# Filling the array: zero-padded score, value and layer-norm matmuls in a two-layer block

### What does this kernel compute?

```python
def _L0_ffn_ref(x, Wq, Wkv, Ws, Wd, Wo):       # H, E, DH = 8, 5, 64
    ...                                        # gates: 3 of 5 experts
    q = jnp.einsum('bthed,bthe->bhtd', q5, sd_g)
    k = jnp.einsum('bthed,bthe->bhtd', k5, ss_g)
    v = jnp.einsum('bthed,bthe->bhtd', v5, ss_g)
    attn = jax.nn.softmax(jnp.einsum('bhid,bhjd->bhij', q * scale, k), axis=-1)
    out = jnp.einsum('bhij,bhjd->bihd', attn, v)
    o5 = jnp.einsum('bthd,dm->bthm', out, Wo).reshape(b, t, H, E, DIM)
    return jnp.einsum('bthem,bthe->btm', o5, md)

x = x + _L0_attn_ref(_layernorm(x, axis=-1), ...)
x = x + _L0_ffn_ref(_layernorm(x, axis=-1), ...)
```

### What does the change do?

Three operands are widened with zeros. The score matmul contracts over 128 rows in place of 64 (rows 64 to 127 of the transposed queries and keys are zeroed once per sequence). The value matmul has 128 stationary columns per key block in place of 65, and so writes 128 PSUM partitions. The layer norm's sums use a 128-column matrix with ones in its first column. To make room, the buffer of exponentials has 8 slots instead of 16, with a wait for the value matmul that read a slot last, and the value tensor and its constant columns are set up after the gates' buffers are released.

```diff
+    sc = np.zeros((128, 128), np.float64)
+    sc[:, 0] = 1.0
+    c["c_sumcol"] = sc.astype(ml_dtypes.bfloat16)
...
-                    PB[0:1, 0:512], onescol_b[:, :], xs[pa][:, :],
+                    PB[:, 0:512], cx.sumcol[:, :], xs[pa][:, :],
...
-                    PB[0:1, 512:1024], onescol_b[:, :], sq[pa][:, :],
+                    PB[:, 512:1024], cx.sumcol[:, :], sq[pa][:, :],
...
-        q_fT = pe(nc.sbuf_tensor(f"qfT{b}", [64, T], BF16))
-        k_fT = pe(nc.sbuf_tensor(f"kfT{b}", [64, T], BF16))
-        vaug = pe(nc.sbuf_tensor(f"vag{b}", [128, NT * 65], BF16))
+        q_fT = pe(nc.sbuf_tensor(f"qfT{b}", [128, T], BF16))
+        k_fT = pe(nc.sbuf_tensor(f"kfT{b}", [128, T], BF16))
...
+        gstack.close()
+        ET = pe(nc.sbuf_tensor(f"ETb{b}", [128, 8 * 512], BF16))
+        cx._et_rd = {}
+        vaug = pe(nc.sbuf_tensor(f"vag{b}", [128, NT * 128], BF16))
+        pr.emit("vector", lambda v: v.memset(q_fT[64:128, :], 0.0))
+        pad_tok = pr.emit("vector", lambda v: v.memset(k_fT[64:128, :], 0.0))
+        cx._pad_tok = pad_tok
+        vz = pr.emit("vector", lambda v: v.memset(vaug[:, :], 0.0))
         vaug_ones = pr.emit("vector", lambda v: v.memset(
-            vaug.ap().rearrange("p (tt j) -> p tt j", j=65)[:, :, 64:65], 1.0))
-        gstack.close()
-        ET = pe(nc.sbuf_tensor(f"ETb{b}", [128, NT * 512], BF16))
+            vaug.ap().rearrange("p (tt j) -> p tt j", j=128)[:, :, 64:65], 1.0),
+            waits=[vz])
...
+                sl = j % 8
...
-                    k_fT[0:64, jj * 128:(jj + 1) * 128],
-                    q_fT[0:64, i2 * 512:(i2 + 1) * 512],
-                    start=True, stop=True))(j, ib, pp), waits=wl)
+                    k_fT[:, jj * 128:(jj + 1) * 128],
+                    q_fT[:, i2 * 512:(i2 + 1) * 512],
+                    start=True, stop=True))(j, ib, pp),
+                    waits=wl + [cx._pad_tok])
...
-                    out=ET[:, jj * 512:(jj + 1) * 512],
+                    out=ET[:, s2 * 512:(s2 + 1) * 512],
...
-                    waits=[lg, negC])
+                    waits=[lg, negC, cx._et_rd.get(sl)])
...
-                    PA[0:65, bk * 512:(bk + 1) * 512], vaug[:, jj * 65:(jj + 1) * 65],
-                    ET[:, jj * 512:(jj + 1) * 512],
-                    start=(jj == 0), stop=(jj == NT - 1)))(j, ib, bank),
+                    PA[:, bk * 512:(bk + 1) * 512], vaug[:, jj * 128:(jj + 1) * 128],
+                    ET[:, s2 * 512:(s2 + 1) * 512],
+                    start=(jj == 0), stop=(jj == NT - 1)))(j, sl, ib, bank),
                     waits=[ex_prev[j], vaug_ones] + list(extra))
+                cx._et_rd[sl] = tok
```

More of the change, by code:

```diff
@@ L189, in build @@
         cx.onescol_b = e(nc.sbuf_tensor("onescol_b", [128, 1], BF16))
+        cx.sumcol = e(nc.sbuf_tensor("sumcol", [128, 128], BF16))
         cx.onescol_f = e(nc.sbuf_tensor("onescol_f", [128, 1], F32))
@@ L232, in emit_const_loads @@
         (cx.onescol_b, "c_onescol_b"), (cx.onescol_f, "c_onescol_f"),
+        (cx.sumcol, "c_sumcol"),
         (cx.ones1f, "c_ones1f"), (cx.ccols, "c_cols"),
@@ L1001, in gen_proj @@
                             if ee == EF - 1 and kind == 2:
-                                oap = (lambda tt: vaug[:, tt * 65:tt * 65 + 64])
+                                oap = (lambda tt: vaug[:, tt * 128:tt * 128 + 64])
                             elif ee == EF - 1 and kind == 1:
@@ L1088, in emit_lg @@
                     PB[:, p2 * 512:(p2 + 1) * 512],
-                    k_fT[0:64, jj * 128:(jj + 1) * 128],
-                    q_fT[0:64, i2 * 512:(i2 + 1) * 512],
-                    start=True, stop=True))(j, ib, pp), waits=wl)
-                ex_prev[j] = pr.emit("scalar", (lambda jj, p2, p_: lambda sc: sc.activation(
-                    out=ET[:, jj * 512:(jj + 1) * 512],
+                    k_fT[:, jj * 128:(jj + 1) * 128],
+                    q_fT[:, i2 * 512:(i2 + 1) * 512],
+                    start=True, stop=True))(j, ib, pp),
+                    waits=wl + [cx._pad_tok])
+                ex_prev[j] = pr.emit("scalar", (lambda jj, s2, p2, p_: lambda sc: sc.activation(
+                    out=ET[:, s2 * 512:(s2 + 1) * 512],
                     in_=PB[:, p2 * 512:(p2 + 1) * 512],
-                    func=AF.Exp, bias=smc[:, p_ + 2:p_ + 3], scale=0.125))(j, pp, (h % 2) * 4),
-                    waits=[lg, negC])
+                    func=AF.Exp, bias=smc[:, p_ + 2:p_ + 3], scale=0.125))(j, sl, pp, (h % 2) * 4),
+                    waits=[lg, negC, cx._et_rd.get(sl)])
             def emit_pv(ib, j, extra=()):
                 bank = ib % 2
-                return pr.emit("tensor", (lambda jj, i2, bk: lambda te: te.matmul(
-                    PA[0:65, bk * 512:(bk + 1) * 512], vaug[:, jj * 65:(jj + 1) * 65],
-                    ET[:, jj * 512:(jj + 1) * 512],
-                    start=(jj == 0), stop=(jj == NT - 1)))(j, ib, bank),
+                sl = j % 8
+                tok = pr.emit("tensor", (lambda jj, s2, i2, bk: lambda te: te.matmul(
+                    PA[:, bk * 512:(bk + 1) * 512], vaug[:, jj * 128:(jj + 1) * 128],
+                    ET[:, s2 * 512:(s2 + 1) * 512],
+                    start=(jj == 0), stop=(jj == NT - 1)))(j, sl, ib, bank),
                     waits=[ex_prev[j], vaug_ones] + list(extra))
+                cx._et_rd[sl] = tok
+                return tok
             for half in range(2):
```

### Where does the old version spend its time?

How to read it: one execution, slowest core, us unless ns; L and a number is a source line. 1 busy time by engine, 2 the same in 40 slices (tenths; PEclk the granted TensorE clock), 3 DMA queues, 4 the chain that set the end, 5 groups by cost and what they waited for, 6 DMA issues and landing times.

```text
span 7706.2 us, 71730 instructions; the slowest of 8 cores (7680.9 to 7706.2 us)
## 1 busy us (share of the span) xinstructions
PE 4421.7 (57%) x18936; PEld 2059.4 (27%) x18936; DVE 3067.4 (40%) x11409; ACT 1231.5 (16%) x2157; POOL 86.2 (1%) x102
## 2 busy tenths in 40 slices
PE   4555553275575575575555555533755755765765
PEld 1222221232232232232212222212322322322322
DVE  4444444533423424323444444445334243333324
ACT  2000002131221122122020000021311221221220
POOL 0000000000000000000000000000000000000000
PEclk8656655566676676675656566555666766766656
DMA  2100000000000000000011000000000000000001
GB/s 53 17 5 9 5 1 9 4 11 7 11 4 7 11 7 7 7 4 1 33 56 16 5 9 5 1 9 4 11 7 11 7 7 7 7 7 7 4 0 44
DMA packets 114309, 84.78 MB, mean 11 GB/s; under 512 B 55519, under 2 KB 105058, under 8 KB 113922
## 3 DMA queue, kind: packets, MB, share of 16 engines
q0 software_dynamic: 101536, 45.49, 5.0%
q1 hardware_dynamic: 12386, 34.71, 1.3%
HBM read 108.90 MB, written 16.78 MB: 16 GB/s over the span
## 4 chain that ended last, share of the span: by engine, by line
PE 53%; DVE 29%; issue 13%; ACT 3%; DVEq 1%; DMA 1%; ACTq 0%; POOL 0%; SPq 0%; POOLq 0%
PE PA L972 12%; PE PA L1100 7%; PE PB L1087 6%; PE PA L1199 4%; DVE gac L1009 3%; DVE ztk L1163 3%; PE PBF L1177 3%; DVE stc L628 2%; DVE zp L1182 2%; DVE xT L1206 2%; PE PB L551 2%; PE PA L529 2%; PE PA L635 2%; PE PB L623 2%; PE PA L642 2%
## 5 line engine op out<-in xcount | busy, mean ns | idle before, releaser
L972 PE MATMUL PA<-wb,xnT 128*128 128x320 bf16 x6144 | 1005.7, 333 | 201.3 <-ACT q5t L978 198.0
L1092 ACT ACTIVATE ETb<-PB,smc 128x512 bf16<-128x512 f32 x1024 | 695.2, 687 | 1522.4 <-PE PB L1087 1521.6
L972 PEld LDWEIGHTS PA<-wb,xnT 128*128 128x128 bf16 x6144 | 656.8, 108 | 535.2 <-issue 211.7
L1177 PE MATMUL PBF<-identb,ztk 128*128 128x128 bf16 (+1 forms) x768 | 203.8, 265 | 816.3 <-DVE ztk L1163 570.4
L1100 PE MATMUL PA<-ETb,vag 128*65 128x512 bf16 x1024 | 620.3, 606 | 73.8 <-ACT ETb L1092 73.3
L978 ACT CAST q5t<-PA 128x320 bf16<-128x320 f32 x768 | 325.9, 425 | 1889.0 <-PE PA L972 1555.8
L1087 PE MATMUL PB<-qfT,kfT 64*128 64x512 bf16 x1024 | 575.2, 573 | 7.5 <-DVE smc L1074 6.6
L1120 DVE CAST oTb<-PA 65x1024 bf16<-65x1024 f32 x32 | 39.1, 1221 | 1110.4 <-PE PA L1100 1110.4
L1199 PE MATMUL PA<-zp,wo_hat 128*128 128x512 bf16 x1280 | 342.1, 420 | 223.0 <-DVE xT L1206 219.2
L1009 DVE SCALAR_TENSOR_TENSOR gac<-q5t,ggt,gac 128x64 f32<-128x64 bf16 x2304 | 455.2, 277 | 0.3 <-DVE gac L994 0.2
L1177 PEld LDWEIGHTS PBF<-identb,ztk 128*128 128x128 bf16 (+1 forms) x768 | 84.6, 110 | 927.6 <-issue 927.6
(11 more groups left out here) (226 smaller groups left out, 4928.6 us busy)
## 6 DMA issues: line engine op xcount, KB each, us to landing
wb<-Wkv POOLq DMA_DIRECT2D x32, 640.0 KB, 6.8
xs<-x SPq DMA_DIRECT2D x32, 512.0 KB
y<-ys SPq DMA_DIRECT2D x32, 512.0 KB
wb<-Wq POOLq DMA_DIRECT2D x16, 640.0 KB, 6.9
wqt<-Wqkv POOLq DMA_DIRECT2D x16, 256.0 KB, 5.1
wkt<-Wqkv POOLq DMA_DIRECT2D x16, 256.0 KB, 6.1
wvt<-Wqkv POOLq DMA_DIRECT2D x16, 256.0 KB, 6.6
wo_hat<-Wo_hat POOLq DMA_DIRECT2D x1, 1280.0 KB, 16.0
```

Source lines behind the costliest of these rows:

```text
L972: mmq = pr.emit("tensor", (lambda aa, tt, bk, pa2: lambda te: te.matmul(PA[:, bk * 512:bk * 512 + 320], xnT[:, aa * T + tt * 128:aa * T + ...
L1092: ex_prev[j] = pr.emit("scalar", (lambda jj, p2, p_: lambda sc: sc.activation(out=ET[:, jj * 512:(jj + 1) * 512], in_=PB[:, p2 * 512:(p2 + ...
L1177: tpz = pbf_wr(bank2, (lambda tt, l2, w2, rb2, bk: lambda te: te.transpose(PBF[rb2:rb2 + w2, bk * 1024 + 256:bk * 1024 + 256 + 128], z_tok ...
```

### What were the times without the change?

| | us |
|---|---|
| time, median of 2 runs | 7729.1 (7700.3 and 7757.9) |
| the profiled execution | 7707.7 |
| its span, slowest core | 7706.2 |
| TensorE matmul busy | 4421.7 (57%) |
| TensorE weight loads busy | 2059.4 (27%) |
| VectorE busy | 3067.4 (40%) |
| ScalarE busy | 1231.5 (16%) |
| mean granted TensorE clock, slowest core | 0.632 of full speed |

### Did it help?

The kernel now needs 3.9% less time.

The change made the kernel faster: 7427.3 us (median of 11 runs) against 7742.2 us before (median of 10), a ratio of 0.9608 with a 95% interval of 0.9571 to 0.9645.

What follows compares the result with a forecast made beforehand. Attention was taken as TensorE bound at 1.2 GHz: 238 us saved, less about 20 and 10, plus some 25, net about 235, rounded down to 230 from a profiled 7707.7 us; 7480 us predicted, range 7380 to 7610.

Steps and rivals of the forecast that it cites:

- TensorE only looks full: Attention's score and value matmuls: 64 of 128 rows and 65 of 128 columns used, so the clock falls; filling them raises it.
- strongest way to the other side: Attention: zeros count for nothing, the clock doesn't rise and wider weight loads add time; about 7780 us, no separate chance given.
- value matmul's wider weight load: Attention's value matmul: load nearly twice as wide, exposed at 1.2 GHz, adding some 0.05 us a key block if clock stays.
- Closeness: Rival from the follow-ups: in attention, hidden weight loads let matmuls follow more closely, and the clock follows that; no chance given.
- at 1.00 ScalarE binds: Attention at the higher clock: exponentials on ScalarE set the pace, 1.62 us for two key blocks, 0.81 us per block.
- The main term: Attention: about four fifths of 1,024 key blocks at 1.2 GHz, each 0.29 us shorter at the higher clock; 238 us gone.
- The small terms: Outside the main saving: about 20 us and 10 us against the change, some 25 us for it.
- The climb at the start of a head: Attention's start in 16 heads: time until the clock rises, about 20 us in all against the change.
- Memsets and wider loads: Setup and matmuls: six memsets and wider weight loads cost 10 us.
- Projections that start at the higher clock: Projections: starting at the higher clock saves some 25 us.
- The layer norm gained nothing: Layer norm's sums: few and waiting for ScalarE anyway, so no gain was counted.

### Why was the prediction right, and where it was not?

**The main cause.** The score matmul streamed through 64 of 128 rows, and with it attention ran at 1.2 GHz: a mean granted clock of 0.55 over its 64 query blocks, 1.10 us a key block, TensorE bound. With zeros in the other 64 rows the clock is 0.94, a key block at the higher clock takes 0.75 us, and the blocks take 784 in place of 1060 us (means of four cores), which is 276 of some 300 us saved. With only the score matmul widened the kernel took 0.9584 of the time before; with only the value matmul widened it took 0.9981, no difference; with neither, 1.0013.

**The mechanism: right in the clock, too wide in the fill.** The prediction said that TensorE only looks full while half of its array is empty, by rows in the score matmul and by columns in the value matmul, and that the clock falls for that. The clock part held: 0.50 became 1.00, with the engine less busy. But the empty columns of the value matmul had no part in it. The prediction's strongest way to the other side, that zeros count for nothing, is refuted: the added rows hold only zeros, and the clock rose. So is the price it gave the value matmul's wider weight load, some 0.05 us a key block: with that matmul alone widened, a key block at the lower clock took 1.08 us in place of 1.10.

The Trainium skill, "TensorE: Matmul & The Clock Gate", Part 1, "What's actually happening", has the clock gate set by how busy the engine has been recently. That isn't enough here: with the value matmul alone widened, TensorE was busy for 12 of 12 us by the profile at a clock of 0.50, and the measurement decides.

**Closeness is not the cause.** The padding also lets the score matmul's weight load hide behind the value matmul ahead of it, which the prediction did not see. With a tiny matmul inserted ahead of the score matmul, that load stood exposed again and a key block took 1.08 us at the lower clock, about as in the kernel before; the clock rose all the same, to a mean of 0.92. The hidden load is worth something by itself: at 0.50 a key block takes 0.96 us in place of 1.10, at 1.00 0.75 in place of 0.78. The clock is the larger part of the 0.35 us per key block: 0.32 come with it where the loads stay exposed (1.10 to 0.78), and 0.21 where they hide (0.96 to 0.75).

The Trainium skill, "TensorE: Matmul & The Clock Gate", Part 3, "The mechanism", says in one sentence that a weight load overlaps a running matmul only when their row groups differ, and in another that a load into the background weight buffer is pulled ahead too. The first is not so here: in the kernel after, a 128-row load starts 0.01 us after the start of a 128-row matmul. Which buffer a load goes to is in no trace. In the kernel with neither matmul widened, a 64-row load behind a 128-row matmul and a 128-row load behind a 64-row matmul both start only with their own matmul, 0.54 us after the start of the one ahead.

**What binds at the higher clock was misread.** The prediction said that at 1.00 ScalarE binds, at 0.81 us a key block. ScalarE was on the chain, but for 0.70 of the 1.62 us that a round of two key blocks took; the rest was the value matmul (0.38), the score matmul behind it (0.33) and gaps. After the change the score matmul's piece is 0.23 and the round 1.52 us, with ScalarE idle for 0.26 of it. So the floor was not ScalarE's, and the hidden load could lower it.

**The main term, 238 us, was mis-sized in its price.** It took four fifths of the key blocks at the lower clock; on one core 815 of 960 spacings between neighbouring exponentials were (0.85). It took 0.29 us for each; 1.10 less 0.75 is 0.35, since the step was read from an unpadded stretch at 0.81 us, where the loads stood exposed. So the time came out at 7427.3 us against 7480 forecast, inside the range. That it came so near is in part luck: the medians lie 315 us apart where 230 were forecast, and the forecast started from one profiled execution of 7707.7 us, 34 us under the median of the kernel before, which hid that much of the error.

**The small terms.** The climb at the start of a head was put at 20 us: a head's first query block takes 13.03 us and the second 11.92, which over 16 heads is 18 us. Memsets and wider loads were put at 10 us: the first head's projections became 7.3 us longer in each sequence (159.4 to 166.7 and 160.8 to 168.1), 14.6 us in all, with the memsets taking 10.6 us of VectorE. Projections that start at the higher clock were put at 25 us: the one behind a head's first query block fell from 10.6 to 8.9 us, 24 us over 14 heads, but others became a little longer, and all projections together, with the 14.6 us, fell by 2.6 us only (1203.7 to 1201.1). With the 278.8 us of the query blocks that leaves some 18 of the 299.2 us of the profiled executions, which are spread over other stretches and were not followed. The layer norm gained nothing, as forecast: its first sums pass in 40.9 us before (90.5 to 131.4) and 41.1 after (89.6 to 130.7).

### What carries over to other kernels?

A stage in which TensorE is busy nearly all the time at a granted clock of 0.50 deserves a look at the row counts of its matmuls: zero rows cost no streaming time here, and brought back the higher clock. Widen one operand at a time, because only the rows paid here; the 128 columns of the value matmul and the layer norm's wide sums brought nothing that showed. Before pricing such a change, follow the chain of waits at the higher clock through all its pieces: here a ring of exponential, value matmul and score matmul takes 1.52 us for two key blocks, 0.61 of it on TensorE, and no single engine is the floor. Whether a third score bank, or a score matmul emitted ahead of the value matmul, would shorten the ring was not run.

### What did the runs show of the hardware that was not expected?

- Rows, not columns, went with the clock: 64 rows in the score matmul gave a mean of 0.55 in attention, 96 gave 0.92, 128 gave 0.94; 65 or 128 columns in the value matmul made no difference (0.94 and 0.94 beside a 128-row score matmul, 0.56 and 0.55 beside a 64-row one).
- A score matmul's weight load of 96 or 128 rows started with the 128-row value matmul ahead of it. One of 64 rows started only with its own matmul, and so did the 128-row load behind a 64-row matmul: 0.54 us between the matmuls' starts at the lower clock.
- The clock went by query block: with 64 rows in the score matmul 26 of 28 blocks that began at 1.00 fell back and none of 36 that began at 0.50 rose; with 128 rows none of 46 fell and 17 of 18 rose.
- A one-column matmul with 32 stationary columns exposed the load of the 128-row score matmul behind it whether it had 64 or 128 rows, and made a key block 0.10 us longer at the higher clock (0.85 against 0.75 us). What decides this was not isolated.
